# Destination rows copied at a block's end with GpSimd's scatters first at an expert border, and x loaded in three parts

### Which function is being tuned?

```python
n = layernorm(x)
h = n @ W_sa
scores = (h @ a_left)[:, None] + (h @ a_right)[None, :]
e = where(adj != 0, exp(-leaky_relu(scores, 0.01)), 0)
x_a = (e / (e.sum(1) + 1e-5)) @ h
x_b = adj @ (n @ W_gcn) + b_gcn
x = x + sigmoid(attn_a * x_a + attn_b * x_b)   # attn_a, attn_b: sigmoids of a linear form of (adj @ n, n)
m = layernorm(x)
gate = m @ gate_w + routing_bias               # 16 experts, top 4, softmax over the chosen
out = swiglu(m, sw1, sw2, sw3)                 # shared expert, hidden width 1365
for e in range(16):
    out += swiglu(m, w1[e], w2[e], w3[e]) * weight[:, e]
return x + out
```

### What does the change do?

In the expert stage GpSimd no longer splits pieces 7 and 8 ahead of an expert's last scatters: it issues each scatter first and splits piece 7 behind the first one and piece 8 behind the second; pieces 9 and 10 are split behind all of them. VectorE's copy of `dest` and `wcol` moves from behind chunk 7 to the block's end, right before `ysb`.

At the head x is loaded in parts of 3, 4 and 4 tiles instead of 5 and 6, the last of them behind the small weights; mean, variance, root and normalisation are done for each part. TensorE transposes three tiles, then projects tile n and transposes tile n + 3 in turn. The low part of the projection weights is made before the first tile's low part, and `gate_w` is waited for later.

```diff
@@ -53,6 +53,7 @@
     LOW_DVE = list(range(NC - FREED - 1))
     LOW_POOL = [j for j in range(NC) if j not in LOW_DVE]
     HIGH_POOL = [NC - 2, NC - 1]
+    LOW_EARLY = [j for j in LOW_POOL if j not in HIGH_POOL]
     HIGH_ACT = [j for j in range(NC) if j not in HIGH_POOL]
     EVEN, ODD = (NC + 1) // 2, NC // 2
 
...
@@ -247,6 +248,9 @@
 
         FILLS = [(r, min(4, XS_TILES - r)) for r in range(0, XS_TILES, 4)]
 
+        AHEAD = 3
+        XN_BANK = [(1, 2, 7)[n % 3] if n < NT - 2 else (2, 7)[n - (NT - 2)] for n in range(NT)]
+
         def norm_bank(t):
 
             if t in LATE:
...
@@ -312,8 +316,8 @@
         HIGH_AT = {j + FREED: j for j in HIGH_ACT if j + FREED < NC - 1}
         LOW_AT = {j + FREED + 1: j for j in LOW_DVE}
         TAKE_X = (5, 7)
-        TAKE_META = 7
-        X_PARTS = [(0, NT // 2), (NT // 2, NT)]
+        X_PARTS = [(0, 3), (3, 7), (7, NT)]
+        NXP = len(X_PARTS)
         TAKE_X_FIRST = (7, 9)
 
         def load_words(eng, name):
...
@@ -352,14 +356,19 @@
         @block.sync
         def _(sp):
 
-            for i, (a, b) in enumerate(X_PARTS):
+            def load_x(i):
+                a, b = X_PARTS[i]
                 sp.dma_start(xres[:, a:b, :], x[a * P:b * P, :].rearrange("(n p) d -> p n d", p=P)).then_inc(x_in[i], 16)
-            sp.dma_start(cw[:, :, 0:D], w_sa.rearrange("(k p) n -> p k n", p=P)).then_inc(par_in, 16)
-            sp.dma_start(cw[:, :, D:2 * D], w_gcn.rearrange("(k p) n -> p k n", p=P)).then_inc(par_in, 16)
+
+            load_x(0)
+            load_x(1)
+            sp.dma_start(cw[:, :, 0:D], w_sa.rearrange("(k p) n -> p k n", p=P)).then_inc(cw_in, 16)
+            sp.dma_start(cw[:, :, D:2 * D], w_gcn.rearrange("(k p) n -> p k n", p=P)).then_inc(cw_in, 16)
             sp.dma_start(wsT[:, :, :], w_saT.rearrange("(k p) n -> p k n", p=P)).then_inc(par_in, 16)
             sp.dma_start(ac[:, :, :], a_cols.rearrange("(k p) n -> p k n", p=P)).then_inc(par_in, 16)
             sp.dma_start(cv[:, :, 0:4], attn_cols.rearrange("(k p) n -> p k n", p=P)).then_inc(par_in, 16)
-            sp.dma_start(gatew[:, :, :], gate_w.rearrange("(k p) n -> p k n", p=P)).then_inc(par_in, 16)
+            load_x(2)
+            sp.dma_start(gatew[:, :, :], gate_w.rearrange("(k p) n -> p k n", p=P)).then_inc(late_in, 16)
             sp.dma_start(adj_sb[:, :, :], adjT.rearrange("(n p) i -> p n i", p=P)).then_inc(adj_in, 16)
             sp.dma_start(gbias[:, :], gcn_bias.partition_broadcast(P)).then_inc(late_in, 16)
             sp.dma_start(abias[:, :], attn_bias.partition_broadcast(P)).then_inc(late_in, 16)
...
@@ -461,9 +470,8 @@
 
                 pool.wait_ge(xT_ready, g * KD + 2 * KD)
                 pool.sem_inc(piece_open, 1)
-                for j in LOW_POOL:
-                    if j not in HIGH_POOL:
-                        split_low(e, j)
+                for j in LOW_EARLY:
+                    split_low(e, j)
 
             def split_late(e, j):
 
...
@@ -515,8 +523,11 @@
                              + (1 - len(HIGH_POOL)))
                 for q in range(size):
                     add_tile(q)
-                    if nxt is not None and q < len(HIGH_POOL):
-                        split_late(nxt, HIGH_POOL[q])
+                    if nxt is not None and q < len(LOW_EARLY):
+                        split_low(nxt, LOW_EARLY[q])
+                if nxt is not None:
+                    for j in HIGH_POOL:
+                        split_late(nxt, j)
 
             def expert(e, nxt):
 
...
@@ -528,8 +539,6 @@
                         pool.reg_add(block_no, block_no, 1)
                 with pool.Else():
                     pass
-                if nxt is not None:
-                    split_early(nxt, pool.snap(block_no, min_val=NSH, max_val=NSH + MAX_ROUTED // 2))
                 kind_now = final_kind(pool, regs)
                 with pool.If(kind_now != 1):
                     add_final(WIDE, nxt)
...
@@ -545,17 +554,24 @@
         @block.scalar
         def _(act):
 
-            act.wait_ge(var_ready, 1)
-            act.activation(rstd[:, :], rstd[:, :], ACT.Sqrt).then_inc(std_ready, 1)
-
-            act.wait_ge(par_in, 16 * 6)
-            act.activation(cwh[:, :, :], cw[:, :, :], ACT.Copy).then_inc(cwh_ready, 1)
-
-            for n in range(NT):
+            def root_first(i):
+                a, b = X_PARTS[i]
+                act.wait_ge(var_ready, i + 1)
+                act.activation(rstd[:, a:b], rstd[:, a:b], ACT.Sqrt).then_inc(std_ready, 1)
+
+            def high_xn(n):
                 act.wait_ge(xnT_psum, n + 1)
                 act.activation(xnTh[:, :, n * P:(n + 1) * P],
-                               ps[n % 4][:, 0:KD * P].rearrange("p (k t) -> p k t", k=KD),
+                               ps[XN_BANK[n]][:, 0:KD * P].rearrange("p (k t) -> p k t", k=KD),
                                ACT.Copy).then_inc(xnTh_ready, 1)
+
+            root_first(0)
+            act.wait_ge(cw_in, 32)
+            act.activation(cwh[:, :, :], cw[:, :, :], ACT.Copy).then_inc(cwh_ready, 1)
+            high_xn(0)
+            high_xn(1)
+            root_first(1)
+            high_xn(2)
 
             def take_srow(b):
                 c, w = b * 512, min(512, NPAD - b * 512)
...
@@ -563,6 +579,10 @@
                 act.activation(srow[:, c:c + w], ps[b][:, 0:w], ACT.Copy).then_inc(srow_ready, 1)
 
             for n in range(NT):
+                if n == 2:
+                    root_first(2)
+                if n + AHEAD < NT:
+                    high_xn(n + AHEAD)
                 act.wait_ge(node_psum, n + 1)
                 act.activation(node[:, n, 0:D], ps[3 + n % 2][:, 0:D], ACT.Copy)
                 act.activation(node_adj[:, n, 0:D], ps[3 + n % 2][:, D:2 * D], ACT.Copy).then_inc(node_act, 1)
...
@@ -745,36 +765,32 @@
                 dve.wait_ge(dve_step, steps[0])
 
 
-            for i, (a, b) in enumerate(X_PARTS):
+            def moments(i):
+                a, b = X_PARTS[i]
                 dve.wait_ge(x_in[i], 16)
                 for n in range(a, b):
                     last = dve.bn_stats(stats[:, n, :], xres[:, n, :])
-            link(last)
-            for n in range(NT):
-                last = dve.bn_aggr(mv[:, n, :], stats[:, n, :])
-            link(last)
-            dve.tensor_scalar(rstd[:, :], mv[:, :, 1], EPS, None, ALU.add).then_inc(var_ready, 1)
-            dve.wait_ge(std_ready, 1)
-            link(dve.reciprocal(rstd[:, :], rstd[:, :]))
-            for n in range(NT):
-                dve.tensor_scalar(xn[:, n, 0:D], xres[:, n, :], mv[:, n, 0:1], rstd[:, n:n + 1],
-                                  ALU.subtract, ALU.mult).then_inc(xn1_ready, 1)
-            dve.memset(node[:, :, D:D + 1], 1.0)
-
-            for n in range(NT):
+                link(last)
+                for n in range(a, b):
+                    last = dve.bn_aggr(mv[:, n, :], stats[:, n, :])
+                link(last)
+                dve.tensor_scalar(rstd[:, a:b], mv[:, a:b, 1], EPS, None, ALU.add).then_inc(var_ready, 1)
+
+            def norm_first(i):
+                a, b = X_PARTS[i]
+                dve.wait_ge(std_ready, i + 1)
+                link(dve.reciprocal(rstd[:, a:b], rstd[:, a:b]))
+                for n in range(a, b):
+                    dve.tensor_scalar(xn[:, n, 0:D], xres[:, n, :], mv[:, n, 0:1], rstd[:, n:n + 1],
+                                      ALU.subtract, ALU.mult).then_inc(xn1_ready, 1)
+
+            def low_xn(n):
                 dve.wait_ge(xnTh_ready, n + 1)
                 cols = slice(n * P, (n + 1) * P)
-                dve.tensor_tensor(xnTl[:, :, cols], ps[n % 4][:, 0:KD * P].rearrange("p (k t) -> p k t", k=KD),
+                dve.tensor_tensor(xnTl[:, :, cols], ps[XN_BANK[n]][:, 0:KD * P].rearrange("p (k t) -> p k t", k=KD),
                                   xnTh[:, :, cols].bitcast(F32), ALU.subtract).then_inc(xnT_ready, 1)
-                if n == 3:
-
-                    dve.wait_ge(cwh_ready, 1)
-                    dve.tensor_tensor(cwl[:, :, :], cw[:, :, :], cwh[:, :, :].bitcast(F32), ALU.subtract).then_inc(cw_ready, 1)
-                if n == 5:
-
-                    dve.wait_ge(u_psum, 1)
-                    dve.tensor_copy(cv[:, :, 4:6], ps[7][:, 0:2 * KD].rearrange("p (k c) -> p k c", k=KD)).then_inc(u_ready, 1)
-            for n in range(NT):
+
+            def take_node(n):
                 dve.wait_ge(node_psum, n + 1)
                 dve.tensor_copy(node_adj[:, n, D:D + 2], ps[5 + n % 2][:, 0:2])
                 dve.tensor_copy(scol[:, n, :], ps[5 + n % 2][:, 2:6]).then_inc(node_dve, 1)
...
@@ -783,6 +799,27 @@
                     dve.wait_ge(srow_psum, n - 1)
                 dve.tensor_copy(srep[:, n % 2, :], scol[:, n, 2:3].to_broadcast([P, P])).then_inc(srep_ready, 1)
 
+            moments(0)
+            norm_first(0)
+            dve.wait_ge(cwh_ready, 1)
```

(66 more changed lines are left out.)

### What did one profiled run look like?

How to read it: one execution, slowest core, us unless ns; L and a number is a source line. 1 busy time by engine, 2 the same in 40 slices (tenths; PEclk the granted TensorE clock), 3 DMA queues, 4 the chain that set the end, 5 groups by cost and what they waited for, 6 DMA issues and landing times. The chain is left out here.

```text
span 945.1 us, 19911 instructions
## 1 busy us (share of the span) xinstructions
PE 890.7 (94%) x6356; PEld 862.5 (91%) x6356; DVE 589.8 (62%) x1198; ACT 462.5 (49%) x927; POOL 301.1 (32%) x238
## 2 busy tenths in 40 slices
PE   4999998999998998999899999999998998999993
PEld 3888887999998998999899989999998998999992
DVE  6276769773446564457665777576586876866561
ACT  3476124333345463446544556463565665655541
POOL 4000032047603105111441344414154525553351
PEclk9999998999999999999999999999999999999997
DMA  9990222323315145114642466353346656664222
GB/s 341 307 252 1 101 68 71 123 77 107 103 36 166 47 113 133 29 29 122 177 123 62 140 163 204 91 145 92 95 130 207 196 148 168 203 169 137 51 36 70
DMA packets 62904, 118.96 MB, mean 126 GB/s; under 512 B 7072, under 2 KB 36136, under 8 KB 62832
## 3 DMA queue, kind: packets, MB, share of 16 engines
q1 hardware_dynamic: 42224, 94.75, 33.2%
q0 software_dynamic: 9968, 12.61, 7.6%
q10 hardware_dynamic: 10672, 11.09, 3.8%
HBM read 93.49 MB, written 26.32 MB: 127 GB/s over the span
## 5 line engine op out<-in xcount | busy, mean ns | idle before, releaser
L1020 DVE TENSOR_TENSOR hl<-hid,hh 128x256 fp32r<-128x256 f32 (+3 forms) x286 | 180.0, 629 | 157.8 <-ACT hh L651 157.6
L1235 PE MATMUL bank<-xTh,w_high 128*128 128x256 f32 (+4 forms) x1144 | 257.5, 306 | 10.0 <-issue 7.2
L454 POOL TENSOR_TENSOR w_low<-stage,w_high 128x768 fp32r<-128x768 f32 x72 | 130.1, 1818 | 422.6 <-DVE xTl L861 272.9
L1235 PE MATMUL bank<-xTh,w_low 128*128 128x256 f32 (+4 forms) x1144 | 250.8, 300 | 0.0
L1235 PE MATMUL bank<-xTl,w_high 128*128 128x256 f32 (+4 forms) x1144 | 250.1, 300 | 0.5 <-DVE xTl L861 0.5
L651 ACT ACTIVATE hh<-hid 128x256 fp32r<-128x256 f32 (+3 forms) x286 | 130.8, 457 | 232.8 <-DVE hid L1030 128.3
L1030 DVE TENSOR_TENSOR hid<-hid,bank 128x256 f32<-128x256 f32 (+3 forms) x286 | 133.9, 468 | 95.4 <-PE bank L1235 92.7
L1235 PEld LDWEIGHTS bank<-xTh,w_high 128*128 128x128 f32 (+1 forms) x1144 | 180.1, 187 | 14.1 <-issue 9.2
L1235 PEld LDWEIGHTS bank<-xTl,w_high 128*128 128x128 f32 (+1 forms) x1144 | 184.7, 187 | 1.4 <-DVE xTl L861 0.9
L1235 PEld LDWEIGHTS bank<-xTh,w_low 128*128 128x128 f32 (+1 forms) x1144 | 185.2, 187 | 0.5
L1246 PE MATMUL bank<-w_low,hh 128*128 128x256 f32 (+1 forms) x682 | 176.8, 285 | 0.6 <-ACT hh L651 0.6
(11 more groups left out here) (161 smaller groups left out, 660.1 us busy)
## 6 DMA issues: line engine op xcount, KB each, us to landing
stage<-in_w_ffn SPq DMA_DIRECT2D x170, 384.0 KB, 3.4
expert_inputs<-fill SPq DMA_DIRECT2D x19, 546.0 KB, 13.1
xg<-expert_inputs ACTq DMA_DIRECT2D x23, 409.5 KB, 4.2
adj_sb<-in_adjT SPq DMA_DIRECT2D x1, 7744.0 KB, 24.0
stage<-in_w_ffn SPq DMA_DIRECT2D x17, 304.0 KB, 2.8
out<-token_sums SPq DMA_DIRECT2D x1, 1354.0 KB, 6.1
token_sums<-ysb ACTq DMA_DIRECT2D x3, 384.0 KB, 3.0
token_sums<-ysb,dest POOLq DMA_INDIRECT x51, 4.2
```

Of the source, the lines that this page charges most:

```text
L454: pool.tensor_tensor(piece(WL, j), raw(e, j), piece(WH, j).bitcast(F32), ALU.subtract).then_inc(low_pool, 1)
L1020: dve.tensor_tensor(hl[0:r, c % 2, 0:n], hid[0:r, c % 2, 0:n], hh[0:r, c % 2, 0:n].bitcast(F32), ALU.subtract).then_inc(hl_ready, 1)
L1235: last = pe.matmul(ps[bank[c % 2]][0:r, 0:n], w[:, o:o + r], x[:, k, 0:n], start=(s == 0), stop=(s == len(terms) - 1))
```

### What were the times without the change?

| | before |
|---|---|
| time, median of 3 runs | 944.46 us (943.68 to 946.28) |
| the profiled execution's own time | 947.08 us |
| its span | 945.1 us |
| mean granted TensorE clock, share of full | 0.982 |
| TensorE (PE) busy | 890.7 us, 94% |
| VectorE (DVE) busy | 589.8 us, 62% |
| ScalarE (ACT) busy | 462.5 us, 49% |
| GpSimd (POOL) busy | 301.1 us, 32% |

### What happened to the run time?

Slower: a run takes 1.2% more time than it did.

The changed kernel took 955.92 us (median of 4 runs, 955.65 to 957.96) against 944.75 us for the kernel before (4 runs): a ratio of 1.0115, 95% interval 1.0094 to 1.0137. The kernel became 11 us slower where 14 us less were forecast. The profiled execution took 955.81 us, with a span of 953.9 us and a granted clock of 0.987.

What follows compares the result with a forecast made beforehand. TensorE, busy 94% of the span, was taken to set the end by its work and few idle microseconds; 944.5 - 5 (head) - 9 (expert borders) = 930.5 us, range 926 to 938.

Steps and rivals of the forecast that it cites:

- 14 us less: Whole kernel: 944.5 us less 5 for the head and 9 for the expert borders, giving 930.5 us.
- 5 us for the head: Start of the kernel: loading three tiles of x first starts projections sooner; net gain 4 to 6 us, put at 5.
- 9 us for the borders: Expert borders: removing VectorE's 20.0 us scatter wait saves 9 of the 10.7 us TensorE waits for hl.
- The cause named for the late scatters: Expert borders: scatters are late because GpSimd splits two pieces before the first and one behind each.
- The predicted risk: Short expert blocks: last two splits late for TensorE, 1.5 us at each of 15 borders, 953 us; slower overall given 0.02.
- just in time: Expert block: postponed splits of the last two pieces end roughly 9 us later, near 557, before the block ends about 563.
- 8.4 forecast: Head: projections start near 11.1 us instead of 19.55, which is 8.4 us sooner.
- let all later stages shift with the first projection: Behind the head: all later stages hang on this chain and should shift with it; net gain put at 5 us.
- some 2.5, as forecast: Head: eight transposed tiles moved between projections cost TensorE at most 3.9 us, about 2.5 at the higher clock.

### Why was the prediction wrong?

**The main cause: GpSimd's subtractions were moved beside VectorE's `hl`, and that term was missing from the sum.** The prediction added up 5 us for the head and 9 us for the borders, and put nothing to what GpSimd's splits do to VectorE at their new place. The changed order puts the low parts of pieces 7 and 8 behind an expert's first two scatters, that is into the first chunks of the next block. There VectorE's `hl`, a subtraction of two SBUF operands, took 2.79 and 3.09 us in place of 0.43 at one border; its mean over 286 rose from 629 to 814 ns, and TensorE, which needs each `hl`, waited for it 25 times, 16.2 us in all. With GpSimd's old order put back and all else as changed, the kernel took 928.0 us in place of 955.9: the order cost 27.9 us. With 760 of the 768 columns of both subtractions left out, it took 932.4 us in the new order and 927.7 in the old: the two subtractions cost 23.5 us at the new place and 0.3 us at the old one. At the new place they lengthened all `hl` together by 67.5 us; at the old one, where they ran mostly beside VectorE's reads of PSUM, by 8.8 us, for which TensorE hardly waited (0.2 us). Two subtractions of the same size whose output nobody reads, added behind the same scatters in the old order, made 928.0 us into 969.0. It is therefore no lateness of a result that costs, but GpSimd's work beside `hl`.

The Trainium skill ("SBUF — State Buffer", section "Who interferes with whom") states that VectorE and GpSimd share one pair of ports under an exclusive lock, and that a VectorE instruction with two SBUF inputs contends with a GpSimd instruction that reads SBUF. The traces agree: the `hl` of 3.09 us was 2.7 us longer than one alone, while a `hid`, with one operand in PSUM, took its usual 0.42 us in the midst of two such subtractions. No run here tested the ports by themselves.

**The predicted gain of the borders was right in its mechanism and somewhat small.** The prediction said that VectorE's wait for the scatters (20.0 us) stands behind TensorE's wait for `hl` (10.7 us) and put 9 us to its removal. From the kernel with only the new head (940.8 us) to the one that also copies the rows at a block's end (928.0 us) it is 12.8 us. TensorE's waits for `hl` fall by 8.5 us of these, from 8.7 to 0.2 us; the runs do not break down the rest. The cause named for the late scatters was right, too: with the scatters first and the copy at its old place VectorE waits for none of them. But the copy alone was enough: with the old order and the late scatters neither VectorE nor, through it, TensorE waits for them any more.

**The predicted risk was the wrong one.** The prediction checked only whether the postponed splits would be ready for TensorE, found them just in time, and priced their lateness at 1.5 us for each of 15 borders, which gave 953 us. That this lies near the measured 955.9 us is chance: the splits were in time, and TensorE waits for no weight piece in the changed kernel's trace. What they did to another engine while they ran was not asked. The trace of the kernel before had the answer: at the border that the prediction cited, GpSimd subtracted for pieces 7 and 8 from 534.37 to 538.03 us and cast piece 9 from 539.21 to 540.60, and VectorE's rows read

```profile
535.67 0.42 DVE L1030 TENSOR_TENSOR hid<-hid,bank 128x256 f32<-128x256 f32 x1
536.58 1.74 DVE L1020 TENSOR_TENSOR hl<-hid,hh 128x256 fp32r<-128x256 f32 x1 [0.48 <-ACT hh L651]
538.24 0.41 DVE L1030 TENSOR_TENSOR hid<-hid,bank 128x256 f32<-128x256 f32 x1
539.13 1.75 DVE L1020 TENSOR_TENSOR hl<-hid,hh 128x256 fp32r<-128x256 f32 x1 [0.48 <-ACT hh L651]
```

that is, two `hl` four times as long as the 0.43 us of an undisturbed one, each ending 0.3 us behind GpSimd's work, and a `hid` at 535.67, wholly beside the subtractions, at its usual 0.42.

**The head: right in direction and near its size.** 5 us (4 to 6) were put to it; the new head alone brought 3.8 us (940.8 against 944.6, and 2.1 to 5.1 by the interval). In the changed kernel's trace projections started 7.9 us sooner (8.4 forecast), and the stage ended only 2.9 us sooner. What came between is in part TensorE's rate, which the prediction left out when it let all later stages shift with the first projection: until 20.3 us a matmul of 512 columns starts every 0.43 us, and from then on every 0.23 us. In the kernel before the step came near 24.2 us. The projections began 7.9 us sooner but the faster rate only about 3.9 us, so 8.6 us of them ran at the slow step in place of 4.7; the additional 3.9 us did the work of about 2.1, a loss of 1.8. The added waits for `srep` (0.73 and 0.22 us) took 1 us more, and the eight transposed tiles some 2.5, as forecast.

That trace is the slowest of its kind in the head. Six more kernels with this same head were profiled: their projections started between 10.5 and 11.2 us, the faster step came between 14.8 and 19.5 us, and the stage ended between 38.7 and 41.2 us, which is 3.4 to 5.9 us sooner than in the one trace of the kernel before. So the 2.9 us are no measure of the head's worth, and the runs do not refute the 5 us.

**The sum.** The head gave 3.8 us, the rows at the block's end 12.8 us, and the order of GpSimd's work cost 27.9 us: 944.6 - 3.8 - 12.8 + 27.9 = 955.9 us. These are steps from one measured kernel to the next, so that they add up proves nothing by itself, and their sizes hold in this sequence alone. With the rows left behind chunk 7 the new order costs 12.1 us (940.8 to 953.0), because there it takes away the wait for the scatters too; with the new order in place the move of the rows brings nothing (953.0 to 955.9). What stays open is a rest of 4.7 us by which the orders differ without the two subtractions. It is not clear of noise, the splits of pieces 9 and 10 also move in that order, and one `hl` beside them took 2.07 us, but no run isolated it.

### What carries over to other kernels?

Before work is moved in time on GpSimd, look at what VectorE does in the new place: here a subtraction of two SBUF operands was held until GpSimd's own subtraction had ended (2.79 us in place of 0.43), and one with a PSUM operand was not (0.42 us). Put GpSimd's subtractions where VectorE mostly reads PSUM; that cost 0.3 us here in place of 23.5. A place where the engine that needs VectorE's result has a lead of more than their length should serve as well, but was not tested by itself. When a change has two cures for one wait, try each alone: here the copy at the block's end took the wait away by itself, and the second cure cost twice what the first one gave.

### What did the runs show of the hardware?

In these traces VectorE is not let in between two GpSimd instructions that follow each other closely. An `hl` that started at 570.20 beside a subtraction on GpSimd ending at 572.24 ended only at 573.29, behind a cast recorded from 571.62 to 573.00; in the kernel with the additional subtractions one took 3.52 us in the same way. The longest `hl` in the changed kernel, of 384 columns and 0.56 us when alone, took 4.28 us and ended 0.4 us behind such a cast.

A subtraction of 128x768 on GpSimd took 2.4 us wherever it came right behind the start of a scatter, whether it met an `hl` or not (2.38 us at 357.99 us in the changed kernel, with none beside it). Two that follow each other with no scatter ahead took 3.65 us together, 1.8 us each. So behind a scatter the longer time is not a price of meeting `hl`. Four subtractions behind a cast, each met by an `hl` 0.66 us after its start, took 2.42 to 2.44 us as well; no run says why.

TensorE's step from 0.43 to 0.23 us for each matmul came 4.7 us after the first projection in the old head, and between 4 and 9 us after it in seven traces of the new one. In all eight the record shows a granted clock of 1.00 over these stretches, so it is seen only in the starts of the matmuls.
